# A layer of test-time training and a mixture of experts: weight requests, bias rows, row buffers and routed sums rearranged

## The diff under test

- GpSimd requests gate and up of unit u as soon as gate and up of unit u - 2 are done, and down of unit u - 1 behind them; before, the wait for down of u - 2 and the request of down of u stood between two units' gate and up.
- The two halves of the bias lie in two rows of one bank, added in one instruction, and bb holds 512 columns. A selecting left operand (half_rows, col_half) picks the row.
- h2m has three buffers, and the statistics of the norm two.
- TensorE's `u` and the first `g` of a step wait for the half of `wa` that they need; the first shared block waits for each output bank separately.
- The routing of the last two steps is spread over the first shared block; flags are read after that block, and the first load of expert rows is issued by ScalarE after the block behind it.
- `add_routed` starts a block sooner, in another order of chunks, and none is left behind the last product.

```diff
             else:
-                grad[1] += [("er", s - 1)]
+                grad[0] += [("l2a", 2 * s)]
...
-    out += [("es", NS - 2), ("l2a", g), ("l2b", g), ("gu", 0), ("l2c", g), ("l2a", g + 1), ("gu", 1), ("l2b", g + 1),
-            ("ht", g), ("gu", 2), ("l2c", g + 1), ("gu", 3), ("ht", g + 1), ("gu", 4), ("er", NS - 1), ("gu", 5),
-            ("es", NS - 1), ("gu", 6), ("gu", 7)]
+    out += [("l2a", g + 1), ("l2b", g), ("gu", 0), ("er", NS - 2), ("gu", 1), ("l2c", g), ("l2b", g + 1), ("gu", 2),
+            ("es", NS - 2), ("ht", g), ("gu", 3), ("l2c", g + 1), ("gu", 4), ("ht", g + 1), ("gu", 5), ("er", NS - 1),
+            ("gu", 6), ("es", NS - 1), ("gu", 7)]
...
         elif kind == "b":
-            uses = [[("v_b", AT["v_b", step] - 1)], [("v_b", AT["v_b", step])]]
+            uses = [[("v_b", AT["v_b", step])]]
...
-            Z_PLACES = [(S1 + 2 + i, fj) for i in range(NGR - 2) for fj in (range(DT) if i < NGR - 3 else range(0, DT, 2))]
-            Z_AFTER = dict(zip(Z_PLACES, range(NCH)))
-            Z_LATE = range(len(Z_PLACES), NCH)
+            Z_ORDER = [*GROUPS[1], *GROUPS[0], *range(8, NCH)]
+            Z_AT = {c16: n for n, c16 in enumerate(Z_ORDER)}
+            Z_ROWS = (((4, 5, 7), (0, 1, 3, 4, 6, 7), (0, 1, 3, 4, 6, 7), (0, 2, 4)) if NGR > 4 else
+                      ((4, 5, 7), (0, 1, 2, 3, 5, 6, 7), (0, 2, 4, 6)))
+            Z_PLACES = [(S1 + 1 + i, fj) for i, row in enumerate(Z_ROWS) for fj in row]
+            Z_AFTER = dict(zip(Z_PLACES, Z_ORDER, strict=True))
...
                     elif kind == "b":
                         s = arg[0]
+                        b = A[BANK[step, 0]]
+                        free_bank(t, step)
                         for jh in range(2):
-                            b = A[BANK[step, jh]]
                             after(t, f"e_G{jh}", "g", s, 1)
-                            free_bank(t, step, jh)
                             for cc in range(2):
-                                m = t.matmul(b[0:1, 0:512], ones_q[:, 0:1],
+                                m = t.matmul(b[0:2, 0:512], col_half[:, 1 - jh:3 - jh],
                                              Gsb[:, cc * D + jh * 512:cc * D + (jh + 1) * 512],
-                                             start=(cc == 0), stop=(cc == 1))
-                            m.then_inc(S["p_b"], 1)
+                                             start=(jh == cc == 0), stop=(jh == cc == 1))
+                        m.then_inc(S["p_b"], 1)
...
-                        else:
-                            after(t, "v_W", "wa", s, dt - 1)
                         for jh in range(2):
+                            if dt:
+                                t.wait_ge(S["v_W"], AT["v_W", ("wa", s, dt - 1)] - 1 + jh)
...
-                        if c16 >= 2:
-                            v.wait_ge(st_hx[c16 % 2], 32 * (c16 // 2))
-                            after(v, "p_ht", "ht", g - 2)
+                        if c16 >= 3:
+                            v.wait_ge(st_hx[c16 % 3], 32 * (c16 // 3))
+                            after(v, "p_ht", "ht", g - 3)
...
-                        for jh in range(2):
-                            v.wait_ge(S["p_b"], AT["p_b", step] - 1 + jh)
-                            q = b_f32[0:1, jh * 512:(jh + 1) * 512]
-                            v.tensor_add(q, q, A[BANK[step, jh]][0:1, 0:512]).then_inc(S["v_b"], 1)
+                        after(v, "p_b", *step)
+                        v.tensor_add(b_f32[:, :], b_f32[:, :], A[BANK[step, 0]][0:2, 0:512]).then_inc(S["v_b"], 1)
...
                     w_matrix(u, wG[u % 2], 0, ld_g[u % 2])
                     w_matrix(u, wU[u % 2], 1, ld_u[u % 2])
-                    if u >= 2:
-                        g.wait_ge(p_y, Y0[FINAL[u - 2] + 1])
-                    w_matrix(u, wD[u % 2], 2, ld_d[u % 2])
+                    for d in ((1,) if u == 1 else () if u == 2 else (u - 1,) if u <= NE else (u - 1, u)):
+                        if d >= 2:
+                            g.wait_ge(p_y, Y0[FINAL[d - 2] + 1])
+                        w_matrix(d, wD[d % 2], 2, ld_d[d % 2])
...
-                for i, chunks in enumerate(GROUPS):
+                for i in (1, 0, *range(2, NGR)):
...
-                    if k == NB:
-                        for c16 in Z_LATE:
-                            add_routed(c16)
```

More of the change, by code:

```diff
@@ L340, in build_program @@
         ld_h2T = [sem(f"ld_h2T{i}") for i in range(3)]
-        st_hx = [sem("st_hx0"), sem("st_hx1")]
+        st_hx = [sem(f"st_hx{i}") for i in range(3)]
         ld_g = [sem("ld_g0"), sem("ld_g1")]
@@ L353, in build_program @@
         a_own, a_c, a_init, a_W0, a_xT, a_g2 = (sem("a_" + n) for n in ("own", "c", "init", "W0", "xT", "gate"))
-        v_own, v_mod, v_flag, v_act, v_y, v_x3, v_z, v_out, v_clamp = (sem("v_" + n) for n in (
-            "own", "mod", "flag", "act", "y", "x3", "z", "out", "clamp"))
-        g_set, g_own, g_row, g_clamp = sem("g_set"), sem("g_own"), sem("g_row"), sem("g_clamp")
+        v_own, v_mod, v_flag, v_act, v_y, v_x3, v_z, v_out = (sem("v_" + n) for n in (
+            "own", "mod", "flag", "act", "y", "x3", "z", "out"))
+        g_set, g_own, g_row, bounded = sem("g_set"), sem("g_own"), sem("g_row"), sem("bounded")
         (o_w, o_hx, o_g, o_sg, o_u, o_act, o_y, o_ye, o_st) = (sem("o_" + n) for n in (
@@ L446, in build_program @@
                 rowstg2 = rctx.enter_context(nc.sbuf_tensor("rowstg2", [P, 2 * D], F32))
-            h2m = TA("h2m", [P, 2 * D], BF16)
+            h2m = TA("h2m", [P, 3 * D], BF16)
             h2stg = TA("h2stg", [P, 2 * D], BF16)
-            b_f32 = TA("b_f32", [1, D], F32)
-            bb = TA("bb", [P, D], BF16)
+            b_f32 = TA("b_f32", [2, 512], F32)
+            bb = TA("bb", [P, 512], BF16)
+            sel_half = TA("sel_half", [P, 2], BF16)
+            col_half = TA("col_half", [P, 3], BF16)
             lnt = TA("lnt", [P, 16], F32)
-            lnt2 = TA("lnt2", [P, 16], F32)
+            lnt2 = TA("lnt2", [P, 32], F32)
             xn = TA("xn", [P, D], BF16)
@@ L589, in h2_cols, with half_rows @@
                 return ap(t, o * D + ht * P, [[width, P], [D, len(GROUPS[i])], [1, P]])
+            def half_rows(jh):
+                return ap(sel_half, jh, [[2, P], [0, P]])
             def kblk(t, et, c):
@@ L784, in tensor_prog @@
                             if et == DT - 1:
-                                t.matmul(R[jh][:, 0:512], ones_q[:, :], bb[:, jh * 512:(jh + 1) * 512],
-                                         start=False, stop=False)
+                                t.matmul(R[jh][:, 0:512], half_rows(jh), bb[:, :], start=False, stop=False)
                             m = t.matmul(R[jh][:, 0:512], kblk(Kft[j % 2], et, c0),
@@ L799, in tensor_prog @@
                         for jh in range(2 * i):
-                            t.matmul(R[2 + jh][:, 0:512], ones_q[:, :], bb[:, jh * 512:(jh + 1) * 512],
-                                     start=False, stop=False)
+                            t.matmul(R[2 + jh][:, 0:512], half_rows(jh), bb[:, :], start=False, stop=False)
                     elif kind == "g":
@@ L806, in tensor_prog @@
                             after(t, "v_nB", "n", s, 6)
-                            if s:
-                                after(t, "v_W", "wa", s - 1, DT - 1)
                         for jh in range(2):
+                            if cc == 0 and s:
+                                t.wait_ge(S["v_W"], AT["v_W", ("wa", s - 1, DT - 1)] - 1 + jh)
                             after(t, f"e_rhs{jh}", *rhs)
@@ L827, in tensor_prog @@
                             after(t, "a_q", "q", j, DT - 1)
-                        row0 = ap(s_ident, 0, [[P, P], [0, P]])
                         for jh in range(2):
@@ L833, in tensor_prog @@
                                          start=(et == 0), stop=False)
-                            t.matmul(b[:, 0:512], row0, bb[:, jh * 512:(jh + 1) * 512], start=False, stop=False)
+                            t.matmul(b[:, 0:512], ap(s_ident, jh, [[P, P], [0, P]]), bb[:, :], start=False, stop=False)
                     elif kind == "o":
@@ L925, in gate_up @@
                             after(t, "a_ht", "ht", NPRE + GROUPS[j][-1])
-                if k == 0 and fj < 2:
-                    t.wait_ge(S["v_o"], TOTAL["v_o"])
                 free = n - 1 if COLS[k] <= 512 and (fj or k == 0 or COLS[k - 1] <= 512) else n
                 for banks, w, evicted, done in ((R[0:2], wG[u % 2], a_g2, p_g2), (R[2:4], wU[u % 2], v_act, p_u2)):
+                    if k == 0 and fj < 2:
+                        t.wait_ge(S["v_o"], AT["v_o", ("o", NS - 1, int(done is p_u2))] - 1 + fj)
                     if free > 0:
@@ L1013, in moe @@
                         gate_up(t, k, fj)
+                    if k == 2:
+                        t.wait_ge(v_flag, 1)
+                        t.reg_load(flag_reg, flag[0:1, 0:1])
                     down(k - 1)
@@ L1098, in scalar_prog @@
```

(53 more changed lines are left out.)

33 lines of the change are left out of this document (15 added, 18 removed).

## The computation

```
h = layernorm(x) * (1 + ca) + sa                    # ca, sa, ... from silu(c) @ wmod
K, V, Q = h @ thK.T, h @ thV.T, h @ thQ.T
for each token:                                     # W and b are carried along the sequence
    g = 2 / d * (W @ k + b - v)
    W -= LR * outer(g, k);  b -= LR * g
    out = W @ q + b
x = x + ga * out
h = layernorm(x) * (1 + cb) + sb
scores = softmax(h @ router_w); the two highest experts of each token, by their scores
routed = sum of score_e * (silu(h @ gate_e) * (h @ up_e)) @ down_e       # 8 experts, 1024 wide
shared = (silu(h @ sgate) * (h @ sup)) @ sdown                           # 2048 wide
x = x + gb * (shared + routed)
```

## The kernel as it stood

| what | value |
|---|---|
| time, median of 3 runs (all three) | 1566.66 us (1562.12, 1566.66, 1639.56) |
| span of the profiled execution, slowest core (core 1) | 1563.3 us |
| spans of role 0 (cores 0, 2, 4, 6) | 1548.5, 1546.9, 1550.1, 1546.7 us |
| spans of role 1 (cores 1, 3, 5, 7) | 1563.3, 1544.1, 1559.4, 1560.3 us |
| busy on core 1: TensorE, VectorE, ScalarE, GpSimd | 1406.2 (90%), 737.5 (47%), 493.9 (32%), 302.4 us (19%) |
| chain that ended last on core 1 | TensorE 70%, DMA 12%, VectorE 9%, issue 5% |
| idle time of VectorE before the add into WT (L1346), and its busy time | 42.8 us, 153.2 us |
| request to landing, median: w1u from uw, pair from gw | 45.3 us, 29.4 us |

### Profiler output for the unedited kernel

One profiled execution on the slowest core, in us unless ns is written; L12 is line 12 of the kernel. 1 busy time (PEld: TensorE's weight loads), 2 busy tenths in 40 slices (PEclk: granted clock), 3 DMA queues, 4 the chain that ended last, 5 costly groups with the idle time before them and its releaser, 6 DMA issues.

```text
span 1563.3 us, 22766 instructions; the slowest of 8 cores (1544.1 to 1563.3 us)
## 1 busy us (share of the span) xinstructions
PE 1406.2 (90%) x7825; PEld 698.3 (45%) x7825; DVE 737.5 (47%) x1278; ACT 493.9 (32%) x784; POOL 302.4 (19%) x209
## 2 busy tenths in 40 slices
PE   1687799999999899999998899999996998999998
PEld 0433444444554454544553444644443443444444
DVE  4445756656563655656555524532221221222488
ACT  2144554444454444445433321122111211211110
POOL 0028876654400001001101110000000000001041
PEclk9999999999999999999999999999998999999999
DMA  9974446658675522222174487489999999792584
GB/s 227 227 162 132 133 137 127 148 116 138 193 182 92 111 73 70 82 68 82 55 163 150 106 208 169 131 206 178 209 207 216 160 189 225 169 197 108 227 313 162
DMA packets 83524, 244.16 MB, mean 156 GB/s; under 512 B 7493, under 2 KB 7621, under 8 KB 79814
## 3 DMA queue, kind: packets, MB, share of 16 engines
q0 software_dynamic: 47440, 112.75, 36.3%
q1 hardware_dynamic: 26866, 89.67, 17.4%
q10 hardware_dynamic: 9092, 40.13, 11.2%
HBM read 262.46 MB, written 78.64 MB: 218 GB/s over the span
## 4 chain that ended last, share of the span: by engine, by line
PE 70%; DMA 12%; DVE 9%; issue 5%; ACT 1%; another core or an unknown queue 1%; POOL 1%; DVEq 0%; ACTq 0%; POOLq 0%; SPq 0%
PE prep L705 8%; PE u L969 7%; DMA w1u<-uw 6%; PE gate L935 5%; PE up L935 5%; PE u L867 5%; PE gate L938 5%; PE up L938 5%; PE up L770 4%; PE up L797 4%; PE prep L969 3%; PE gate L770 3%; DMA w1u<-suw 3%; PE gate L787 2%; DVE WT L1346 2%
## 5 line engine op out<-in xcount | busy, mean ns | idle before, releaser
L1470 DVE TENSOR_TENSOR act<-up,sgb 128x512 bf16<-128x512 f32 (+1 forms) x128 | 84.2, 658 | 320.6 <-PE up L938 200.7
L1126 ACT ACTIVATE sgb<-gate 128x512 bf16<-128x512 f32 (+1 forms) x128 | 73.1, 571 | 449.3 <-PE gate L938 233.0
L1346 DVE TENSOR_TENSOR WT<-WT,u 128x512 f32<-128x512 f32 x240 | 153.2, 679 | 42.8 <-PE u L867 42.2
L867 PE MATMUL u<-Gsb,Ktk 128*128 128x512 bf16 x480 | 127.2, 388 | 27.9 <-DVE WT L1346 26.8
L1096 ACT CAST Wbf<-WT 128x1024 bf16<-128x1024 f32 x120 | 124.7, 1041 | 5.7 <-DVE WT L1346 5.6
L1664 POOL DMA_INDIRECT hx<-h2m,sl x28 | 29.1, 1039 | 429.9 <-DVE sl L1453 424.2
L705 PE MATMUL prep<-hft,s_thK 128*128 128x512 bf16 x448 | 105.0, 379 | 5.2 <-ACT hft L1034 2.8
L1606 POOL TENSOR_SCALAR x2b<-x2b,silc 128x1024 f32<-128x1024 f32 x28 | 80.9, 2889 | 34.1 <-DMA x2b<-wmod 32.9
L938 PE MATMUL gate<-hfe,pair 128*128 128x512 bf16 x256 | 65.2, 401 | 21.8 <-DMA w1u<-uw 21.8
L867 PEld LDWEIGHTS u<-Gsb,Ktk 128*128 128x128 bf16 x480 | 43.6, 99 | 84.0 <-issue 48.0
L787 PE MATMUL gate<-Wbf,Kft 128*128 128x512 bf16 x256 | 79.6, 385 | 0.0
(11 more groups left out here) (261 smaller groups left out, 2297.0 us busy)
## 6 DMA issues: line engine op xcount, KB each, us to landing
hx<-zero ACTq DMA_DIRECT2D x4, 5120.0 KB, 32.0
x2b<-wmod POOLq DMA_DIRECT2D x32, 512.0 KB, 5.7
yx<-ring SPq DMA_DIRECT2D x32, 512.0 KB, 7.0
xb<-x SPq DMA_DIRECT2D x18, 512.0 KB, 5.5
wmb<-wmod SPq DMA_DIRECT2D x16, 512.0 KB, 17.1
hx<-zero ACTq DMA_DIRECT2D x4, 2048.0 KB, 17.5
pair<-gw POOLq DMA_DIRECT2D x4, 2048.0 KB, 29.4
w1u<-uw POOLq DMA_DIRECT2D x4, 2048.0 KB, 45.3
```

Of the source, the lines that this page charges most:

```text
L867: m = t.matmul(U[jh][:, 0:512], Ktk[s % 2][:, cc * D + dt * P:cc * D + (dt + 1) * P], Gsb[:, cc * D + jh * 512:cc * D + (jh + 1) * 512], s ...
L1346: v.tensor_add(w, w, U[jh][:, 0:512]).then_inc(S["v_W"], 1)
L1470: v.tensor_mul(act[k % 2][:, fj * ACW:fj * ACW + COLS[k]], R[2 + n % 2][:, 0:COLS[k]], sgb[n % 2][:, 0:COLS[k]]).then_inc(v_act, 1)
```

## Measured

Change in run time: -3.0%.

The changed kernel takes 1518.53 us (median of 4 runs, 1516.66 to 1520.10) against 1564.93 us before (median of 4 runs, 1562.12 to 1639.56): a ratio of 0.970, 95% interval 0.968 to 0.972. Some runs are disturbed (the cores of a die show a lower granted clock and take some per cent longer); the ratios, intervals and stages and the times of the experiments leave them out. The four cores of role 0, 1546.9 to 1550.1 us before, now take 1510.1 to 1518.3 us; those of role 1, 1544.1 to 1563.3 us before, now 1497.0 to 1499.9 us. The slowest core was one of role 1 and is now one of role 0.

What follows compares the result with a forecast made beforehand. TensorE bounds the kernel; only its waits can go. Role 1: 1563 - 18 - 9 - 4 - 3 = 1529 us; role 0: 1549 - 7 - 7 - 3 and some 7 more, 1525 us; runs slightly above: 1533 us, range 1512 to 1553.

Steps and rivals of the forecast that it cites:

- Weights requested sooner: Role 1's experts: the earlier request covers 21.8 us of waits for up weights; 15 us won, and 3 us for the clock.
- a full DMA: Role 1's experts: DMA share is 1.06; if the engines are truly full, part of the wait for weights comes back.
- `u` and the half waits: Recurrence: `u` waits 26.8 us on core 1, 34.2 us on core 0; 0.4 us won per wait, 7 to 9 us.
- The bias bank: Recurrence: bias in one bank releases the other; waits for b_f halve, 4 us on core 1, 7 us on core 0.
- Third buffer and threaded routing: Both roles: a few us each from the third buffer and the threaded routing, mostly off the path; 3 us taken.
- The routed sums: End of role 0: sums start a block sooner, saving some 7 us of the 11.4 us waited for tmpy.
- The way in which the kernel would have been slower: Three shared blocks: sums before products wait for gathered rows, holding TensorE 6.8 us in each; 1587 us, slower 0.03.

## Looking back

### Why the prediction was right, and where its sum was off

The forecast was faster, 1533 us within 1512 to 1553; 1518.53 us came. The direction and the reason held: TensorE bounds the kernel, and only its waits, on both roles, could go. The sizes were off, and in two places the step itself.

**The main cause.** The time is that of the slowest core, so both roles had to get shorter: role 1, the slower one before, by 58 us (mean span 1556.8 to 1498.5) and role 0 by 35 us (1548.1 to 1513.1). Role 0 now sets the end, and its 35 us are 16 in the recurrence, 5 in the first shared half and 16 in the end, less 2 at the start. The largest parts of it are the new places of the routed sums (16 us) and the bias update that no longer holds two PSUM banks (10 us on role 0, 18 on role 1), as putting back one part at a time shows. With the routed sums at their old places alone the kernel took 1533.98 us, 15.5 more. With the old order of PSUM banks around the bias update alone it took 1530.32 us, 11.8 more. With two row buffers alone, on another chip, the time was 0.978 of before against 0.970, of two runs only; an estimate gives the third buffer about 7 us of role 0's span. With the old weight requests alone it took 1518.32 us, no more than with the new ones. A new wait takes some of the gain back: role 0 now stands 8.7 us for the first up weights, just ahead of the first shared half.

**Chance had a part in the number.** The prediction summed 34 us for role 1 and 24 for role 0; 58 and 35 us came. Role 1, which it took for the one that ends last, has a mean span of 1498.5 us, 31 us under the 1529 us of its sum and under the stated range. The time was only 14.5 us off because role 0, whose sum was the closer one, ends last.

**Weights requested sooner: 18 us on role 1, of them 3 for the clock.** Right in mechanism and nearly in size: with the old order alone role 1's experts took 349.5 us in place of 332.6, of which 13.5 us are waits and 3.4 us products at a lower granted clock. But they moved only the role that no longer sets the end, where the prediction had it still setting it (1529 against 1525 us). That a full DMA could give part of the wait back was right to fear: the share stays at 1.05, gate and up requested sooner fly longer (up 50.3 us against 42.6), and core 1 still waits 6.1 us once.

**`u` and the half waits: 9 and 7 us.** This step failed: it counted 0.4 us of each of the waits of the update product `u` for VectorE's add into WT as time won. With waits for both halves put back alone the kernel took 1517.19 and 1519.13 us, no more than with the whole change. Core 1's wait for WT was again 26.8 us in 23 times, as before the change, 10.5 us more than with half waits. But its recurrence was only 4.8 us longer, role 1's on average 3.2 us, and role 0's was 2.8 us shorter. On core 0 the wait moved to another line: with waits for both halves 5.6 us more were waited for WT, but 7.5 us fewer for the bias add. The row counted a wait, and the prediction took it for time. The Trainium skill, "Perfetto Trace Analysis", section "Optimization Strategy", says to find the gaps on the limiting engine and to start what ends them sooner; for this gap the runs differ, since taking it away gave back less than half of it on core 1 and nothing on role 0.

**The bias bank: 4 and 7 us.** The mechanism was right (a neighbour no longer waits for the add), the term too small: the order of banks alone is worth 18.4 us on role 1 and 10.0 on role 0. The prediction took half of one line of waits, 7.9 us on core 1, where four lines waited for that add, 18.0 us together, of which 0.5 us are left. And it counted the clock only in the experts: with the old order of banks alone 8.1 of role 1's 18.4 us are products that took longer, as many as after the change, at a granted clock of 0.98 to 0.99 in place of 1.00. The Trainium skill, "Perfetto Trace Analysis", section "Optimizing Tensor Performance", says that independent groups of products should rotate through different PSUM banks, so that emptying one overlaps the products of the next; this case agrees, with 18.4 us for a group that held both banks.

**Third buffer and threaded routing: 3 us, "mostly off the path".** This step failed for the buffer. VectorE stood for 18.2 us before the row buffers of core 0, waiting for scatters, and with two buffers alone that was 16.5 us again. TensorE then waited 31.0 us for VectorE's adds into WT in place of 23.7, and 7.0 us for the rows in place of 2.7. VectorE is idle for half of the span, but the adds that TensorE waits for stand behind that wait in its program. Role 0's recurrence and shared half were 15 us longer than with the whole change; that run is from a chip on which the kernel before is 10 us longer on role 0, so about 7 us is what can be put down to the buffer. What the threading of the routing alone does was not tried.

**The routed sums: 7 of 11.4 us.** Too small: 16 us. The wait for tmpy (VectorE's reading of a down product, which stands behind the sums in its program; 11.4 us before, 2.1 and 1.5 after) was one part; the sums left for the end and the clock went with it. With the sums at their old places alone TensorE was busy for 226.9 us of role 0's end in place of 222.5, with as many products, at a granted clock of 0.97 to 0.98 in place of 0.99 to 1.00. The way in which the kernel would have been slower, sums that hold the products, did not happen: core 0's waits for tmpy are these 3.6 us, and 0.8 us are waited for VectorE's other products of the shared blocks (act).

**The sum.** For role 0's recurrence the parts put back alone add up to 10.0 + 10.2 - 2.8 = 17.4 us, of 16.2 gained. For role 1's they add up to 18.4 + 6.2 + 3.2 = 27.8 of 36.2 us; the other 8 are not located. The 10.2 and 6.2 us of the row buffers hold the difference of the chips, so that the first sum comes out is no proof of its parts.

### What to carry to other kernels

Where cores work in two roles, a change must be priced on each, and the price that counts is that of the role that is slowest after it: 17 us off role 1's experts were worth nothing here once role 0 set the end. A line of waits is not time: 10.5 us of one line came back and that core's stage grew by 4.8 us, the other role's by nothing, while a bank held too long cost more than its own line, because waits at other products and a lower granted clock came with it. Look for the engine that is half idle and yet stands in order before what the busy one needs.

### What was not expected of the hardware

Weights that were requested about a down block sooner landed only partly sooner. Before, the down weights were requested 1 us ahead of gate and up (1062.0, 1062.9 and 1063.8 us on core 1), after it 15 us behind them (1097.9, 1098.8 and 1113.5). With the DMA share at 1.05 the up weights' flight grew from 42.6 to 50.3 us, and that of the down weights, now behind gate and up in the same queue, from 18.0 to 54.1 us, at no cost to TensorE: none of its waits is for down weights. On role 0, whose experts work on 640 rows, the same loads bring no wait: its experts took 407.3 us with either order.
